# Working the last four heads of the last query chunk in two halves of 256 queries

## What was changed

The last cell is split into two of 256 queries each (`cells` now has 17 entries of chunk, group, first and last tile of queries). Its first half has 14 blocks of keys, its second 16. In both, a block's scores of all four heads fill one score tile of 1024 columns and one exponential, where the other cells have two heads of 512 queries to a tile and two exponentials to a block. The halves have their own maxima and their own turn, and their maxima are stored with eight DMAs instead of four. Both halves add into the same PSUM bank, which is copied once, after the second. The three late blocks and the early tiles, which the program gives to the last cell but one and to the last, thereby belong to the first and the second half.

```diff
-    cells = [(c, n) for c in range(CPB) for n in range(NQ)]
+    whole = [(c, n, 0, TPC) for c in range(CPB) for n in range(NQ)]
+    LAST = whole[-1][:2]
+    HALF = TPC // 2
+    cells = whole[:-1] + [(*LAST, 0, HALF), (*LAST, HALF, TPC)]
     NG = len(cells)
-    blocks = [(g, j) for g, (c, _) in enumerate(cells) for j in range(TPC * (c + 1))]
+    blocks = [(g, j) for g, (c, _, _, end) in enumerate(cells) for j in range(TPC * c + end)]
     first_block = [blocks.index((g, 0)) for g in range(NG)] + [len(blocks)]
     COLS = QH * TPC
     ROWS_STORED = 16 * HALVES * SHARE
+
+    def rows_stored(g):
+        return ROWS_STORED * (PAIR if is_split(g) else 1)
+
     NEGATE = 3
 
 
-    def cut(c, j):
-        return max(0, P * (j - TPC * c))
+    def queries(g, j):
+        c, _, start, end = cells[g]
+        return P * max(start, j - TPC * c), P * end
+
+
+    def count(g, j):
+        t0, t1 = queries(g, j)
+        return t1 - t0
+
+
+    def is_diagonal(g, j):
+        return j >= TPC * cells[g][0] + cells[g][2]
+
+
+    def is_split(g):
+        return cells[g][:2] == LAST
+
+
+    first_part = [0]
+    for g, _ in blocks:
+        first_part.append(first_part[-1] + (1 if is_split(g) else SHARE))
+    block_of_part = [b for b in range(len(blocks)) for _ in range(first_part[b + 1] - first_part[b])]
...
+            if is_split(g):
+                if i == 0:
+                    return []
+                return [(i, h, c, 0)] + ([(0, h, c, CH // 2)] if i == 1 else [])
...
-        for i in range(TPC):
+        for i in range(start, end):
...
-        for x in range(3):
-            if x < 2:
-                steps.append(("scores", b, x))
-            elif b:
-                steps.append(("product", b - 1, 0))
-            share = (len(todo) - before + 2 - x) // (3 - x)
+        places = [("scores", b, half) for half in range(first_part[b + 1] - first_part[b])]
+        places += [("product", b - 1, 0)] if b else []
+        for x, place in enumerate(places):
+            steps.append(place)
+            share = -(-(len(todo) - before) // (len(places) - x))
             steps += [("peak", w, 0) for w in todo[before:before + share]]
             before += share
...
+        def scores_of(tile, g, h, first_column, columns):
+            at = first_column + (CH // 2 * (h // SHARE) if is_split(g) else 0)
+            return tile[:, h % SHARE, at:at + columns]
+
+
+        def sums_index(g):
+            return whole.index((*cells[g][:2], 0, TPC))
...
+                            if not is_split(g):
+                                sp.dma_start(qst[c % BUFS][row:row + 1, head:head + PAIR, :
+                                                           ].rearrange("o a (i t) -> o (a i) t", t=P),
+                                             mrow[g % 2][COLS // SHARE * e:COLS // SHARE * (e + 1), i, :]
+                                             ).then_inc(m_loaded[g], 16)
+                                continue
+                            for a in range(PAIR):
+                                at = TPC * (PAIR * e + a) + start
+                                sp.dma_start(qst[c % BUFS][row:row + 1, head + a, P * start:P * end
+                                                           ].rearrange("o (i t) -> o i t", t=P),
+                                             mrow[g % 2][at:at + end - start, i, :]).then_inc(m_loaded[g], 16)
...
-                    for e in range(2):
-                        h = 2 * half + e
+                        pe.wait_ge(m_loaded[g], rows_stored(g))
+                    pe.wait_ge(exp_done, START + s - 1)
+                    some = range(QH) if is_split(g) else range(SHARE * half, SHARE * (half + 1))
+                    for h in some:
                         keys = kst[j // TPC][rows_of(h), column(n, h), P * (j % TPC):P * (j % TPC + 1)]
-                        last = nc.tensor.matmul(score[half][:, e, 0:wd], keys,
-                                                qst[c % BUFS][rows_of(h), column(n, h), t0:CH],
+                        last = nc.tensor.matmul(scores_of(score[s % 2], g, h, 0, wd), keys,
+                                                qst[c % BUFS][rows_of(h), column(n, h), t0:t1],
                                                 start=True, stop=not diag)
-                    if diag:
-                        for part in range(2):
-                            for e in range(2):
-                                rows, queries = rows_of(e), slice(HROWS * part, HROWS * (part + 1))
-                                last = nc.tensor.matmul(score[half][:, e, queries], first.pick[part][rows, :],
-                                                        first.mask_kq[rows, :], start=False, stop=(part == 1))
+                        if diag and h % SHARE:
+                            for part in range(2):
+                                for e in (h - 1, h):
+                                    rows = rows_of(e)
+                                    last = nc.tensor.matmul(scores_of(score[s % 2], g, e, HROWS * part, HROWS),
+                                                            first.pick[part][rows, :], first.mask_kq[rows, :],
+                                                            start=False, stop=(part == 1))
                     last.then_inc(scored, 1)
...
-                    wd = CH - cut(cells[g][0], j)
-
-                    act.wait_ge(pv_done, START + b - PROBS + 1)
-                    for half in range(2):
-                        act.wait_ge(scored, START + 2 * b + half + 1)
-                        nc.scalar.activation(prob[(2 * b + half) % (2 * PROBS)][:, :, 0:wd], score[half][:, :, 0:wd],
-                                             ACT.Exp, scale=by).then_inc(exp_done, 1)
-                    if g and j == 0:
+                    wd = count(g, j)
+                    for s in range(first_part[b], first_part[b + 1]):
+                        if s >= 2 * PROBS:
+                            act.wait_ge(pv_done, START + block_of_part[s - 2 * PROBS] + 1)
+                        act.wait_ge(scored, START + s + 1)
+                        src, dst = score[s % 2], prob[s % (2 * PROBS)]
+                        if is_split(g):
+                            src, dst = (x[:, :, :].rearrange("p e (a t) -> p (e a) t", a=PAIR) for x in (src, dst))
+                        nc.scalar.activation(dst[:, :, 0:wd], src[:, :, 0:wd], ACT.Exp, scale=by).then_inc(exp_done, 1)
+                    if g and j == 0 and not (is_split(g) and is_split(g - 1)):
                         copy_sums(g - 1)
```

More of the change, by code:

```diff
@@ L934, in attention_stage @@
     ROWS_STORED = 16 * HALVES * SHARE
+    def rows_stored(g):
+        return ROWS_STORED * (PAIR if is_split(g) else 1)
     NEGATE = 3
-    def cut(c, j):
-        return max(0, P * (j - TPC * c))
+    def queries(g, j):
[12 more added lines that the diff above has]
+    block_of_part = [b for b in range(len(blocks)) for _ in range(first_part[b + 1] - first_part[b])]
     def units(g):
-        c, _ = cells[g]
+        c, _, start, end = cells[g]
         def diagonal(i, h):
+            if is_split(g):
+                if i == 0:
+                    return []
+                return [(i, h, c, 0)] + ([(0, h, c, CH // 2)] if i == 1 else [])
             if i == 1:
@@ L959, in units @@
                 found += [diagonal(i, h) for h in heads if diagonal(i, h)]
-        assert sum(len(unit) for unit in found) == TPC * QH * (c + 1)
+        assert sum(len(unit) for unit in found) == (end - start) * QH * (c + 1)
         return [("unit", g, unit) for unit in found]
@@ L995, in attention_stage, with work @@
     MASK_COLUMNS = 128
-    def work(c, j):
-        return CH - cut(c, j) + (MASK_COLUMNS if j >= TPC * c else 0)
+    def work(g, j):
+        return count(g, j) + (MASK_COLUMNS if is_diagonal(g, j) else 0)
     def order():
@@ L1005, in order @@
         for g in range(1, NG - 1):
-            c, n = cells[g]
+            c, n = cells[g][:2]
             goal[g] += int(LEAD * n / NQ * (ready[g + 1] - ready[g])) if c + 1 < CPB else 0
@@ L1009, in order @@
         for b, (g, j) in enumerate(blocks):
-            columns = [work(cells[g][0], i) for i in range(TPC * (cells[g][0] + 1))]
-            whole = sum(columns[:len(columns) - EARLY]) if g == NG - 2 else sum(columns)
+            columns = [work(g, i) for i in range(first_block[g + 1] - first_block[g])]
+            total = sum(columns[:len(columns) - EARLY]) if g == NG - 2 else sum(columns)
             before = max(ready[g] - w, 0)
-            upto = goal[g] + -(-(goal[g + 1] - goal[g]) * min(sum(columns[:j + 1]), whole) // whole)
+            upto = goal[g] + -(-(goal[g + 1] - goal[g]) * min(sum(columns[:j + 1]), total) // total)
             upto = max(upto, w)
@@ L1108, in rows @@
                 def rows(g):
-                    c, n = cells[g]
+                    c, n, start, end = cells[g]
                     sp.wait_ge(peak_read, START + turn_of[g] + 1)
@@ L1113, in rows @@
```

(28 more changed lines are left out.)

## What the kernel has to compute

```python
xn = _layernorm(x)
qk = xn @ W_attn                       # q, k: 16 heads of 16; v = heads of xn
scores = jnp.einsum('bhtd,bhsd->bhts', q, k) * scale
scores = jnp.where(causal, scores, NEG_INF)
y = jnp.einsum('bhts,bhsd->bhtd', jax.nn.softmax(scores, axis=-1), v)
e = v[:, :, 1:, :] - y[:, :, :-1, :]
...                                    # qa, ka: activations of q, k2
y2 = jnp.tril(qa @ ka^T) @ e           # shifted down by one row
out = x + merge(y) @ W_proj + merge(y2) @ W_proj + ffn(xn)
```

## Baseline

| | us |
|---|---|
| median of 3 runs (lowest to highest) | 563.22 (562.55 to 563.42) |
| the profiled execution, its own time | 562.38 |
| its span, slowest core (core 3) | 560.7 |
| spans of all cores | 554.8 to 560.7 |
| TensorE matmul busy | 493.4 (88%) |
| VectorE busy | 447.5 (80%) |
| ScalarE busy | 326.0 (58%) |
| GpSimd busy | 51.1 (9%) |

### Its profile

The page is one execution under the profiler, slowest core; times in us unless marked ns, Lnnn a source line. Parts: engine busy times, 40 slices in busy tenths (PEclk is TensorE's granted clock), DMA queues, the critical chain, the costliest instruction groups (busy, mean ns, idle before and its releaser), DMA issues. The chain is left out here.

```text
span 560.7 us, 10996 instructions; the slowest of 8 cores (554.8 to 560.7 us)
## 1 busy us (share of the span) xinstructions
PE 493.4 (88%) x4108; PEld 196.5 (35%) x4108; DVE 447.5 (80%) x1178; ACT 326.0 (58%) x412; POOL 51.1 (9%) x106
## 2 busy tenths in 40 slices
PE   0969997887899999999999999999999997877997
PEld 0545765132323223222222231322322222423885
DVE  2478273986989999999999999999999992532774
ACT  1065533464456776577766667777777887664000
POOL 1721000200010100030000000000000000211222
PEclk9989999577879999999999999999999999989999
DMA  7327941053002400000704000000000003312001
GB/s 196 103 76 214 197 142 34 16 83 61 31 20 54 82 20 21 1 19 2 114 2 151 2 0 2 2 1 2 2 0 2 1 1 95 117 36 77 12 20 48
DMA packets 29158, 28.88 MB, mean 52 GB/s; under 512 B 3505, under 2 KB 28338, under 8 KB 29106
## 3 DMA queue, kind: packets, MB, share of 16 engines
q1 hardware_dynamic: 26626, 24.26, 17.9%
q10 hardware_dynamic: 1840, 1.84, 1.1%
q0 software_dynamic: 640, 2.10, 1.0%
HBM read 16.52 MB, written 11.54 MB: 50 GB/s over the span
## 5 line engine op out<-in xcount | busy, mean ns | idle before, releaser
L1317 ACT ACTIVATE prob<-score 128x1024 f32<-128x1024 f32 (+3 forms) x320 | 271.3, 895 | 125.6 <-PE score L1188 68.4
L1342 DVE TENSOR_REDUCE pmax<-slot 128x1 f32<-128x512 f32 x384 | 239.3, 682 | 7.3 <-PE slot L1153 7.1
L1153 PE MATMUL slot<-kst,qst 64*128 64x512 f16 (+3 forms) x640 | 187.8, 365 | 25.7 <-DVE pmax L1337 7.8
L1181 PE MATMUL score<-qst,kst 64*128 64x512 f16 (+3 forms) x640 | 151.8, 356 | 2.5 <-ACT prob L1317 2.1
L1204 PE MATMUL acc<-prob,val 128*17 128x512 f32 (+3 forms) x1280 | 152.7, 549 | 0.2 <-ACT yraw L1298 0.2
L1153 PEld LDWEIGHTS slot<-kst,qst 64*128 64x128 f16 x640 | 50.0, 95 | 207.4 <-DVE pmax L1342 126.7
L1337 DVE CUSTOM_DVE_ANT_0 sums<-slot,mask_qk 128x256 bf16<-128x256 f32 (+3 forms) x256 | 111.0, 485 | 5.0 <-PE slot L1153 2.5
L1181 PEld LDWEIGHTS score<-qst,kst 64*128 64x128 f16 x640 | 38.1, 95 | 22.9 <-ACT prob L1317 11.3
L1188 PE MATMUL score<-mask_kq,pick 64*128 64x64 f16 x512 | 44.4, 195 | 0.0
L1188 PEld LDWEIGHTS score<-mask_kq,pick 64*128 64x128 f16 x512 | 34.9, 99 | 11.4 <-issue 1.8
L1204 PEld LDWEIGHTS acc<-prob,val 128*17 128x17 f32 x1280 | 21.6, 96 | 36.3 <-issue 31.7
(11 more groups left out here) (153 smaller groups left out, 362.8 us busy)
## 6 DMA issues: line engine op xcount, KB each, us to landing
kst<-k_scratch SPq DMA_DIRECT2D x24, 128.0 KB, 4.3
qst<-q_scratch SPq DMA_DIRECT2D x24, 128.0 KB, 6.5
x_all<-x_in SPq DMA_DIRECT2D x4, 512.0 KB, 9.8
xn_scratch<-xn SPq DMA_DIRECT2D x4, 512.0 KB, 5.5
q_scratch<-part SPq DMA_DIRECT2D x8, 256.0 KB, 3.5
k_scratch<-part SPq DMA_DIRECT2D x8, 256.0 KB, 3.2
y_scratch<-yt POOLq DMA_DIRECT2D x8, 256.0 KB, 2.3
earlier_yraw<-y_scratch SPq DMA_DIRECT2D x4, 512.0 KB, 4.5
```

The costliest lines, as they stand in the source:

```text
L1153: last = nc.tensor.matmul(slot[w % SLOTS][:, at:at + wd], qst[c % BUFS][rows_of(h), column(n, h), P * i:P * (i + 1)], kst[seg][rows_of(h), ...
L1181: last = nc.tensor.matmul(score[half][:, e, 0:wd], keys, qst[c % BUFS][rows_of(h), column(n, h), t0:CH], start=True, stop=not diag)
L1317: nc.scalar.activation(prob[(2 * b + half) % (2 * PROBS)][:, :, 0:wd], score[half][:, :, 0:wd], ACT.Exp, scale=by).then_inc(exp_done, 1)
L1342: last = nc.vector.tensor_reduce(dst, src, AX.X, ALU.max)
```

## Expected

The prediction took the last row maxima's stage as bound by full TensorE and VectorE; 12 us lost, 10 us gained in the tail and about 1 us for narrower matmuls and doubled stores gave 563.2 + 3 = 566 us, range 558.5 to 571.

## Timing with the edit

Slower: a run takes 1.8% more time than it did.

| | before | after |
|---|---|---|
| median of 4 runs, us (lowest to highest) | 563.16 (562.55 to 563.42) | 573.22 (572.93 to 573.52) |
| ratio to before | | 1.018 (95% interval 1.0163 to 1.0198) |
| the profiled execution, us | 562.38 | 572.93 |
| spans of its cores, us | 554.8 to 560.7 | 563.8 to 570.9 |

The kernel is 10.1 us slower. Runs in which the cores of one half of the chip showed a lower clock and took some per cent longer are left out of every time here. Up to 434 us the two traces run alike. The slowest core of before was core 3, so core 3 is read here (span 570.3 us after). These are its windows after, in the columns of the earlier trace rows: the last row answers to the one there.

A forecast was written before the change was run, and what follows sets the result against it.

The forecast's parts named there:

- the sum of three terms: Whole kernel: 12 us lost, 10 us gained in the tail, about 1 us for narrower matmuls and doubled stores; 563.2 + 3 = 566 us.
- 12 us lost up to the last four heads' scores: Last cell's first scores start near 482.5 instead of 470.5, from eleven half blocks (8.7 us) and three earlier blocks (3.4 us).
- TensorE has no room in that stage: Stage of the last four heads' row maxima: TensorE busy 13.72 of 14 us, so moved score and value matmuls land on it.
- ScalarE has the most room: Same row maxima stage: ScalarE, busy 11.56 of 14 us, has more room than TensorE or VectorE.
- About 1 us for narrower matmuls and doubled row stores: Split last cell: narrower matmuls and doubled row stores together cost about 1 us.
- The tail gives back 10 us, since the waits for the loads grow: Tail to the last copy of sums: 41.1 us becomes 31, as half blocks cover less of the early tiles' loads.
- The way to the other side: TensorE's busy time hides slack behind VectorE's slots; maxima end 7 us later, not 12; 559 us. Chance of faster: 0.32.

## Review

### Why the prediction was right in its direction and wrong in its size

The prediction was 566 us (558.5 to 571); measured were 573.2 us, from 563.2.

**The step that failed** is the sum of three terms: 12 us lost up to the last four heads' scores, about 1 us for narrower matmuls and doubled row stores, 10 us given back behind. The mechanism was right in the main, and every term was too kind; TensorE's idle time beside the squeezed exponentials (2.3 us) and its lower clock behind the waits were put at nothing. On core 3 the last maxima ended 14.5 us later, the doubled stores alone took 1.9 us more, and the rest gave back 8.4 us: 8.1 us in place of 3. The mix stage behind took 1.6 us more on this core, within what it varies by from core to core; together its span grew by 9.6 us.

**The main cause.** TensorE was full where the split puts the first half, so its score and value matmuls lengthen that stage by about what they cost, and what leaves the tail isn't given back in full. On core 3 the stretch up to the last row maxima grew by 14.5 us, 12.2 of it TensorE's busy time; the tail from the last cell's first scores shrank by 8.4 us. Two runs show the bound: with seven value products done twice (priced at 6.9 us, 5.4 us by TensorE's busy time, and nothing for any other engine) the maxima ended 5.8 us later and the kernel took 581.0 us; with half of the exponentials' columns left out in that stage, 15.2 us of ScalarE's time, they ended only 3.8 us earlier and it took 569.8 us. Two others show what the tail keeps: without the later loads of the early tiles the changed kernel took 567.1 us, and with the same two halves placed behind the maxima and the early tiles spread over both it took 563.0 us, as long as the kernel before. So with the same work put elsewhere the 10 us are gone. That halves are free by themselves isn't shown: the spread tiles also took away the 3.3 us (mean of the cores) that the kernel before waits for their loads, and the kernel before wasn't run with its own tiles spread.

**TensorE has no room in that stage.** Right in the main. Forecast for the moved work were 12 us (eleven half blocks at 0.79 us and 3.4 us for three blocks of the cell before); TensorE's busy time rose by 12.2 us on core 3 and 12.8 in the mean of the cores. That it fits so well is in part luck: by the starts of the instructions a half block takes 0.88 us and half of a whole block 0.76, so the eleven come to 9.7 us and not 8.7. And busy time isn't load: with half of the exponentials' columns left out, the same matmuls of the stage kept TensorE busy for 37.1 us instead of 39.4. The Trainium skill, on its page "Trainium Kernel Development and Optimization", section "Performance Expectations", calls matmul busy time "a bad metric for how close a kernel is to roofline", since matmuls are pipelined; the trace agrees by these 2.3 us, and it took the doubled products to show that the rest was no room.

**ScalarE has the most room.** Right before the change, and misleading: the cell ahead of the last had to pass its 32 exponentials beside about 30 units of the row maxima, where it had been 50. ScalarE was busy for 13.29 of 14 us there, and TensorE's idle time in the stage rose from 1.7 to 4.0 us. The prediction had put nothing down for it. Halving the exponentials' columns took 3.8 us off.

**About 1 us for narrower matmuls and doubled row stores.** Too small. The stores alone took 1.9 us: the second half's first scores came 6.4 us behind the turn of the last maxima where it was 4.5 us. SyncE's stores on core 3, four before and eight after, are

```profile
466.62 2.67 SPq L1114 DMA_DIRECT2D qst<-mrow  x4
...
481.10 4.77 SPq L1161 DMA_DIRECT2D qst<-mrow  x8
```

(start, us), 2.1 us more, and TensorE idled for 2.62 us behind them. Keeping six instead of three half blocks for that time filled the wait; the kernel took 571.9 us, with an interval too wide to tell the gain's size. The narrower matmuls come on top: 26 half blocks take the place of 13 whole ones, at 0.12 us more each, about 3 us by this estimate.

**The tail gives back 10 us, since the waits for the loads grow.** Mis-sized. It gave 8.4 us on core 3 and 7.4 in the mean of the cores. The waits grew as forecast but little, from 3.3 to 4.3 us in the mean of the cores. The term that was missing is the clock: TensorE's granted clock over the tail was 0.84 of full speed where it was 0.96. With the two levels 1.2 and 2.4 GHz, 0.84 over 32.7 us means 10.5 us at the lower one, against 3.3 us before; at half speed these cost up to 5.2 and 1.6 us, an estimate of up to 3.6 us for the difference. In the mean of the cores TensorE spent 6.9 us at the lower level behind the last maxima, 1.3 us before, which makes up to 2.8 us. On core 3 each drop came within 2 us of the end of an idle time of TensorE: after 2.62 us for the stored rows a product of 256 columns took 1.06 us instead of 0.63, and again after 2.12 us for a load. From 488.52 on, core 3's TensorE worked at the lower level without a wait, and by 496.61 the product was back at 0.62 us. The Trainium skill says in "TensorE: Matmul & The Clock Gate", Part 1, that "the default state is throttled, and activity releases the throttle"; on the release the trace agrees.

**Summed up on core 3.** From 434 us to the copy of the last sums, TensorE's busy time rose by 4.8 us (the lower clock and the narrower matmuls, whose shares these runs don't part) and its idle time by 3.3 us (2.3 up to the maxima, 2.4 for the stores, 1.5 less in the tail): 8.1 us, where the prediction had 3.

**The way to the other side**, slack hidden under TensorE's busy time with maxima only 7 us later and 559 us in all, didn't come: the maxima ended 14.5 us later. Some slack was there, the 2.3 us of busy time that went with the exponentials' columns, but it was far from enough.

What stays open: how the kernel before would fare without its later loads or with its tiles spread, whether the store of the rows in four pieces would give the 1.9 us back, and why three half blocks taken out of the full stage gave back 1.3 us and not 2.4. The first three weren't tried.

### What to carry to other kernels

Before work is pulled under another stage, ask for every engine that it brings with it, not only for the one that has room: here the exponentials had room and their matmuls didn't. Work that moves from a stage with waits into a full one leaves the waits behind, so price the old place by what remains there (loads, the way of a store) and not by the share of blocks that leaves. Halving a block halves the cover of every fixed time that was hidden behind it; then the things to hide have to be spread over more blocks: with both halves behind the maxima, that alone took the kernel from 569.9 to 563.0 us.

### What the runs showed of the hardware

- The length of an idle time doesn't tell by itself whether TensorE's clock falls. In the kernel that kept six half blocks behind the maxima, TensorE idled 1.59 us for the last maxima on all eight cores; within 2 us the clock fell on three of them (a product of 256 columns then took 1.06 us instead of 0.63) and stayed up on five. On core 3 of the kernel before, an idle time of 1.77 us was followed by the first product below (512 columns, full clock) and one of 2.40 us by the second:

```profile
487.74 1.05 PE L1204 MATMUL acc<-prob,val 128*17 128x512 f32 x8
...
495.51 1.91 PE L1204 MATMUL acc<-prob,val 128*17 128x512 f32 x8
```

With the tiles spread, TensorE idled 1.32 us for the last maxima and, on core 7, never over 0.30 us at a time after them, and the granted clock stayed at 1.00 for 39 us.
- Small stores are paid by the issue: each of eight stores of 0.5 KB took SyncE 0.60 us (4.77 / 8), hardly less than each of four of 2 KB (2.67 / 4 = 0.67 us).
